# The first batch element's output of a two-layer mixture kernel: turned by VectorE in 32 by 32 blocks in place of TensorE turns

## The chip, the cores and the metric

One core of a Trainium2 chip runs the whole program. The metric is the device time of one execution in microseconds (us), as the median of several runs.

## The reference

The input `x` has two batch elements of 1024 tokens by 256 features, in float32. Two residual layers follow one another:

```python
x = x + layer0(x, itok_gate, ...)   # three shared dense relu layers, two chosen experts, a softmax gate
x = x + layer1(x, itok_part, ...)   # gelu(x @ fc1.T + b1), then @ fc2.T (192 columns) beside one chosen expert (64 columns)
```

Both layers go from 256 features up to 1024 and back down to 256. What the change touches is only the last step: the result stands in the kernel feature by token, and the output must be token by feature.

## The kernel before, in words

TensorE does all products with one side split in a high and a low part, so that one product is three matmuls of 128x128 by 128x512 (lines 655 to 658: high by high, high by low, low by high). An up projection of one step takes seven such products (a Strassen scheme, `PRODUCTS` on line 56), the down projection of a step eight. The work runs in 12 passes (`PASSES`, line 41) of four steps each, 48 iterations `it` from 0 to 47. Passes 10 and 11 (iterations 40 to 47) are layer 1 for batch element 0 and for batch element 1. In iteration `it` TensorE does the down products of step `it` between the up products of step `it + 1`, in an order written out by hand:

```python
up(it+1,"P1") down(it,"11",0) up(it+1,"P6") down(it,"11",1) up(it+1,"P2") down(it,"21",0) up(it+1,"P7") down(it,"21",1)
up(it+1,"P5") down(it,"22",0) up(it+1,"P4") down(it,"22",1) up(it+1,"P3") down(it,"12",0) down(it,"12",1)
```

That is 15 products, 45 matmuls, an iteration. Iteration 47 has only the eight down products. ScalarE applies gelu to the sums (line 881), writes the high parts (line 890) and saves the first product (line 863). VectorE makes the sums (`total`, line 1125: U2, U3, 22, 21 and 12 for each step) and the low parts (`low`, line 1136). Each engine runs its own list in order and waits on semaphores.

The output of layer 1 is collected in `mix[:, tile, k, :]`, 128 features by 512 tokens: two tiles `t` of tokens and two halves `k` of the features for each batch element. VectorE's `take_out` (line 1152) writes it there: for batch element 0 in iterations 43 (`t` = 0) and 44 (`t` = 1), for batch element 1 at the end.

From there to the output, before the change, for piece `n` = 2t + k of batch element `b`:

- `turn_y(b, n)` on TensorE (lines 763 to 773): four transposes of 128x128 against the identity into the PSUM bank `aux_ps`. For `b` = 0, pieces 0 and 1 stand in iteration 45 and pieces 2 and 3 in iteration 46, each time one behind `down(it, "21", 1)` and one behind `up(it+1, "P3")` (lines 825 to 828 and 836 to 839). For `b` = 1 the first stands within iteration 47 (line 844) and three behind it (line 847).
- `y_copy(b, n)` on ScalarE (lines 967 to 976): `aux_ps` into `nat_y`, which is the weight staging buffer `stage_up`, free by then. Since all turns go through the one bank `aux_ps`, each turn waits for the copy ahead of it (`y_rows`).
- `store(b, n)` on SP, the DMA queue (lines 452 to 459): one DMA of 256 KB, in runs of 512 bytes.

The end is a wait of SP for all stores (line 515).

A transpose of 32 by 32 blocks stands in the kernel already, in the other direction: batch element 1 of `x` comes in through 16 DMAs of 64 KB in runs of 128 bytes (`load_x`, line 321), and VectorE turns it (`x_back_turn`, line 1298).

Of the kernel before, what the change touches and what calls it, by code (L numbers as in the profile page):

```python
# [5 lines left out]
def residual_moe_program(nc, x, itok_gate, itok_part, expert_wi, expert_wo, share_wi, share_wo, gate_vecs,  # L6
# [16 lines left out]
    B, S, D = x.shape  # L23
# [5 lines left out]
    T = 512  # L29
    TB = S // T  # L30
    DK = D // P
    NF = F // P
    J = NF // 2
    SHARPNESS = 10.0
    REST = SHARED - P
    Q = 32
    NQ = P // Q
# [10 lines left out]
    L1_SET = NSETS - 1  # L48
    L1_PASS = FIRST_PASS[L1_SET]
# [22 lines left out]
    LOW_DVE = [[X_T1, X_T2, X_T3, X_T4], [X_B11, X_B21, X_B22, X_T2, X_T1], [X_T3, X_T4], [X_T2, X_T3, X_B22]]  # L72
    LOW_POOL = [[], [X_T3, X_T4], [X_B11, X_B21, X_T1, X_B22, X_T2],
                [X_B11, X_T1, X_B21, X_T4]]
# [24 lines left out]
    def set_count(m, j):  # L99

        return J * m + 1 + (j if m else [1, 2, 3, 0].index(j))
# [5 lines left out]
    with ctx:  # L107
# [3 lines left out]
        def sem(name):  # L111
            return ctx.enter_context(nc.semaphore(name))
# [15 lines left out]
        mix = sb("mix", [P, B * TB, DK, T])  # L128
# [41 lines left out]
        def half(j, i):  # L170
            return stage_up[:, j, 4 * i:4 * i + 4, :].rearrange("p s c -> p (s c)")
# [45 lines left out]
        out_stored = sem("out_stored")  # L217
# [11 lines left out]
        x_ready = [sem(f"x_ready{q}") for q in range(4)]  # L229
# [32 lines left out]
        mix_part = sem("mix_part")  # L262
        mix_step = sem("mix_step")
        y_turned = sem("y_turned")
        y_rows = sem("y_rows")

        GATE_STEPS = 5
# [21 lines left out]
        def evacuated(t, p):  # L289
            return p + 1  # L290

        @block.sync
        def _(sp):
# [152 lines left out]
            def hold(p, t):  # L446
# [2 lines left out]
                sp.dma_start(held[i, b, t], spill[:, DK * t:DK * (t + 1), :].rearrange("p k n -> p (k n)"))\  # L449
                    .then_inc(held_out[t], 16)  # L450

            def store(b, n):
                t, k = divmod(n, DK)
                cols = slice(k * P, (k + 1) * P)
                out_rows = out.rearrange("b (n p) d -> p (b n) d", p=P)
                tile = TB * b + t
                sp.wait_ge(y_rows, 4 * b + n + 1)
                sp.dma_start(out_rows[:, 4 * tile:4 * tile + 4, cols], nat_y[:, tile, :, cols])\
                    .then_inc(out_stored, 16)

            for it in range(NS):
                p, j = divmod(it, J)
                if j == 0 and p and PASSES[p - 1][2] == "share":
                    hold(p - 1, 1)
                if it == 1:
                    keep_x(1)
                    sp.wait_ge(wu_ready, set_count(0, 1))
                    load_pair(1, *source(1))
                    sp.wait_ge(wd_ready, dn_count(0, 0))
                    load_pair_down(0, *source(1))  # L470
                if it - 1 in UP_SPLIT and UP_SPLIT[it - 1][0] < L1_SET:
                    m, n = UP_SPLIT[it - 1]
                    sp.wait_ge(wu_ready, set_count(m, n))
                    if m + 1 < L1_SET:
                        load_pair(n, *source(m + 1))
                    else:
                        load_turned(n)
                if it - 1 in DN_SPLIT and DN_SPLIT[it - 1][0] < L1_SET:
                    m, n = DN_SPLIT[it - 1]
                    sp.wait_ge(wd_ready, dn_count(m, n))  # L480
                    if m + 1 < L1_SET:
                        load_pair_down(n, *source(m + 1))
                    else:
                        load_turned_down(n)
                if it == 7:
                    keep_x(0)
                if it in KEEP_AT:
                    keep_turned(KEEP_AT.index(it))
                if it in RAW_AT:
                    load_raw(RAW_AT.index(it))  # L490
                if it == 28:
                    load_back(0, 0)
                if it == 30:
                    load_back(0, 1)
                if it == 32:
                    load_back(0, 3)
                if it == 33:
                    load_back(0, 2)
                if it == 35:
                    load_back(1, 0)  # L500
                if it == 38:
                    load_back(1, 3)
                if it == 39:
                    load_back(1, 1)
                    load_back(1, 2)
                if it == 40:
                    load_rows()
                if j == J - 1 and PASSES[p][2] == "share":
                    hold(p, 0)
                if it in (46, 47):  # L510
                    for n in range(2):
                        store(0, 2 * (it - 46) + n)
            for n in range(4):
                store(1, n)
            sp.wait_ge(out_stored, 16 * 4 * B)


        @block.gpsimd
# [135 lines left out]
        def _(pe):  # L654
# [108 lines left out]
            def turn_y(b, n):  # L763
                t, k = divmod(n, DK)
                pe.wait_ge(out_taken[t], evacuated(t, L1_PASS + b))
                if b or n:
                    pe.wait_ge(y_rows, 4 * b + n)
                else:
                    pe.wait_ge(mix_step, 4 * B)
                for j in range(T // P):  # L770
                    cols = slice(j * P, (j + 1) * P)
                    mm = pe.transpose(aux_ps[:, cols], mix[:, TB * b + t, k, cols], ident[:, :])  # L772
                mm.then_inc(y_turned, 1)
# [35 lines left out]
            for it in range(NS):  # L809
                if it == X_STEP[3] - 1:  # L810
                    last_operands(it)
                    continue
                up(it + 1, "P1")
                if it == 40:
                    gate_second(1)
                down(it, "11", 0)
                up(it + 1, "P6")
                down(it, "11", 1)
                up(it + 1, "P2")
                down(it, "21", 0)  # L820
                up(it + 1, "P7")
                if it == 28:
                    gate_first(0)
                down(it, "21", 1)
                if it == 45:
                    turn_y(0, 0)
                if it == 46:
                    turn_y(0, 2)
                up(it + 1, "P5")
                down(it, "22", 0)  # L830
                up(it + 1, "P4")
                if it == 28:
                    gate_second(0)
                down(it, "22", 1)
                up(it + 1, "P3")
                if it == 45:
                    turn_y(0, 1)
                if it == 46:
                    turn_y(0, 3)
                down(it, "12", 0)  # L840
                if it == 39:
                    gate_first(1)
                if it == NS - 1:
                    turn_y(1, 0)
                down(it, "12", 1)
# [4 lines left out]
        def _(act):  # L850
# [115 lines left out]

            def y_copy(b, n):
                t, k = divmod(n, DK)
                if b == 0 and n == 0:
                    act.wait_ge(wu_ready, set_count(L1_SET, J - 1))  # L970
                    act.wait_ge(x_ready[3], len(LOW_DVE[3]))
                    act.wait_ge(x_ready_pool[3], len(LOW_POOL[3]))
                    act.wait_ge(mix_step, 4 * B)
                act.wait_ge(y_turned, 4 * b + n + 1)
                act.copy(nat_y[:, TB * b + t, :, k * P:(k + 1) * P],
                         aux_ps[:, :].rearrange("p (j c) -> p j c", c=P)).then_inc(y_rows, 1)

# [34 lines left out]
            for it in range(NS):  # L1012
# [53 lines left out]
                    high(s, "22")  # L1066
                if it == 41:
                    scaled(2)
                if it in (45, 46):
                    y_copy(0, 2 * (it - 45))  # L1070
                if s < NS:
                    high(s, "21")
                if it == 1:
# [18 lines left out]
                    third(1, 3)  # L1092
                if it == 42:
                    x_highs(3, X_T2, X_T3, X_B22)
                if it in (45, 46):
                    y_copy(0, 2 * (it - 45) + 1)
            for n in range(4):
                y_copy(1, n)

# [2 lines left out]
        def _(dve):  # L1102
# [192 lines left out]
            def x_back_turn(t, k):  # L1295
                if k == 0:
                    dve.wait_ge(x_blocks[t], 16 * DK * NQ)
                dve.transpose(spill[:, DK * t + k, :], mix[:, TB + t, k, :]).then_inc(x_back, 1)

            def turn(j):  # L1300
                if j:
                    dve.wait_ge(turned_out[0], 16 * min(j, J))
                    dve.wait_ge(turned_out[1], 16 * j)
                if j < J:
                    dve.wait_ge(raw_in[0], 16 * NQ * DK * (j + 1))
                    dve.transpose(back[:, 2, :], back[:, 0, :]).then_inc(turned, 1)
                    dve.wait_ge(raw_in[1], 16 * NQ * 4 * (j + 1))
                else:
                    dve.wait_ge(raw_in[1], 16 * NQ * (4 * J + DJ - SJ))
                dve.transpose(back[:, 3, :], back[:, 1, :]).then_inc(turned, 1)  # L1310
# [18 lines left out]
            for it in range(NS):  # L1329
# [81 lines left out]
                    x_lows(3, X_T2, X_T3)  # L1411
                if it in TURN_AT:
                    turn(TURN_AT.index(it))
            take_out(NP - 1, 1)


# [24 lines left out]
```

## Time and profile before

| what | value |
|---|---|
| median of 3 runs | 518.1 us (517.31 to 519.04) |
| the profiled execution, whole | 518.1 us |
| its span, first to last instruction | 516.2 us |
| TensorE (PE) busy | 98% of the span |
| VectorE (DVE) busy | 67% |
| ScalarE (ACT) busy | 49% |
| GpSimd (POOL) busy | 41% |
| mean granted TensorE clock | 0.996 |

The span is read off the trace; the 1.9 us beside it are start and end of the execution outside its instructions. The shares are means over the whole span: what counts for this change is what happens in the last 36 us.

### The profile page before, as it was taken

Reading aid. Unit: us, or ns where it says so; the run is one execution under the profiler, and the core shown is the slowest. Engines: PE = TensorE matmul, PEld = TensorE weight load, DVE = VectorE, ACT = ScalarE, POOL = GpSimd, SP = SyncE. Lnnn points to the kernel's source line nnn. Section 1 sums busy time; section 2 is a strip of 40 time slices with the busy share of each in tenths; the row PEclk is TensorE's granted clock in tenths of the full one; section 3 lists DMA queues with packets and bytes.
Section 4 is the critical chain, followed back from the end, with each engine's and each line's share of the span. In section 5 each row is a group of like instructions: output and inputs, shape, how many; then the busy total and the mean of one; then the engine's idle time right before and its main releaser. Section 6 shows DMA issues by size and latency. Waiting matters only on the chain.

```text
span 516.2 us, 6858 instructions
## 1 busy us (share of the span) xinstructions
PE 507.0 (98%) x2243; PEld 416.6 (81%) x2243; DVE 345.4 (67%) x539; ACT 252.7 (49%) x432; POOL 213.6 (41%) x238
## 2 busy tenths in 40 slices
PE   8999999999999999999999999999999999999996
PEld 6788888888888888888888888888888887877884
DVE  3898665566566666566576566776766578897652
ACT  4645334622433454444343244464455468875662
POOL 2966026430015446534632003457677752761000
PEclk9999999999999999999999999999999999999998
DMA  8752202242322433432120023318331340000023
GB/s 262 146 183 63 83 20 79 113 94 63 72 93 76 108 124 78 125 88 77 45 78 22 0 83 102 124 46 279 104 101 43 126 160 0 1 0 2 0 62 102
DMA packets 63720, 44.26 MB, mean 86 GB/s; under 512 B 33732, under 2 KB 55236, under 8 KB 63684
## 3 DMA queue, kind: packets, MB, share of 16 engines
q1 hardware_dynamic: 63124, 43.29, 28.1%
q10 hardware_dynamic: 560, 0.52, 0.3%
q8 instruction: 18, 0.29, 0.2%
q14 instruction: 18, 0.15, 0.1%
HBM read 30.95 MB, written 12.85 MB: 85 GB/s over the span
## 4 chain that ended last, share of the span: by engine, by line
PE 91%; DVE 4%; ACT 2%; DMA 1%; issue 1%; POOL 0%; DVEq 0%; SPq 0%; ACTq 0%
PE out_ps L658 16%; PE out_ps L657 16%; PE out_ps L656 16%; PE up_ps L656 14%; PE up_ps L658 14%; PE up_ps L657 14%; DMA mix<-in_x_dram 1%; PE aux_ps L772 1%; DVE hid_lo L1136 1%; DVE up_ps L1125 1%; PE out_ps L759 1%; ACT up_ps L881 1%; DVE x_lo L1268 0%; ACT hid_hi L890 0%; DVE x_lo L1277 0%
## 5 line engine op out<-in xcount | busy, mean ns | idle before, releaser
L888 ACT ACTIVATE hid_hi<-up_ps 128x512 fp32r<-128x512 f32 x159 | 95.4, 600 | 132.3 <-DVE up_ps L1125 100.3
L656 PE MATMUL out_ps<-hid_hi,wd_hi 128*128 128x512 f32 x384 | 150.1, 391 | 0.0
L534 POOL TENSOR_TENSOR wu_lo<-stage_up,wu_hi 128x896 fp32r<-128x896 f32 x32 | 68.1, 2128 | 197.3 <-ACT wu_hi L898 197.3
L658 PE MATMUL out_ps<-hid_hi,wd_lo 128*128 128x512 f32 x384 | 149.5, 389 | 0.0
L657 PE MATMUL out_ps<-hid_lo,wd_hi 128*128 128x512 f32 x384 | 149.5, 389 | 0.0
L1125 DVE TENSOR_TENSOR up_ps<-up_ps,u 128x512 f32<-128x512 f32 x141 | 98.4, 699 | 57.4 <-PE up_ps L658 53.8
L656 PE MATMUL up_ps<-x_hi,wu_hi 128*128 128x512 f32 x335 | 131.5, 392 | 1.8 <-POOL x_lo L572 1.1
L658 PE MATMUL up_ps<-x_hi,wu_lo 128*128 128x512 f32 x335 | 130.4, 389 | 0.0
L657 PE MATMUL up_ps<-x_lo,wu_hi 128*128 128x512 f32 x335 | 130.4, 389 | 0.0
L1133 DVE SCALAR_TENSOR_TENSOR hid_lo<-up_ps,hid_hi 128x512 fp32r<-128x512 f32 x159 | 108.5, 682 | 23.6 <-ACT hid_hi L888 23.6
L658 PEld LDWEIGHTS out_ps<-hid_hi,wd_lo 128*128 128x128 f32 x384 | 72.1, 188 | 15.0
L657 PEld LDWEIGHTS out_ps<-hid_lo,wd_hi 128*128 128x128 f32 x384 | 72.1, 188 | 14.9
L656 PEld LDWEIGHTS out_ps<-hid_hi,wd_hi 128*128 128x128 f32 x384 | 72.1, 188 | 14.8
L656 PEld LDWEIGHTS up_ps<-x_hi,wu_hi 128*128 128x128 f32 x335 | 63.0, 188 | 17.6 <-issue 2.5
L1125 DVE TENSOR_TENSOR u<-up_ps,p_copy 128x512 f32<-128x512 f32 x47 | 32.4, 689 | 61.5 <-PE up_ps L658 54.3
L658 PEld LDWEIGHTS up_ps<-x_hi,wu_lo 128*128 128x128 f32 x335 | 62.9, 188 | 13.0
L657 PEld LDWEIGHTS up_ps<-x_lo,wu_hi 128*128 128x128 f32 x335 | 63.0, 188 | 12.6
L863 ACT COPY p_copy<-up_ps 128x512 f32<-128x512 f32 x47 | 27.6, 588 | 79.2 <-PE up_ps L658 79.1
L540 POOL TENSOR_TENSOR wd_lo<-stage_dn,wd_hi 128x512 fp32r<-128x512 f32 x32 | 41.4, 1294 | 26.6 <-ACT wd_hi L905 26.6
L1125 DVE TENSOR_TENSOR u<-up_ps,u 128x512 f32<-128x512 f32 x47 | 32.4, 689 | 6.6 <-PE up_ps L658 5.5
L898 ACT CAST wu_hi<-stage_up 128x896 fp32r<-128x896 f32 x32 | 30.3, 947 | 3.8 <-POOL stage_up L530 3.8
L881 ACT ACTIVATE up_ps<-up_ps,b 128x512 f32<-128x512 f32 x32 | 21.3, 665 | 19.3 <-DVE up_ps L1125 13.5
(121 smaller groups left out, 333.0 us busy)
## 6 DMA issues: line engine op xcount, KB each, us to landing
held_share<-spill SPq DMA_DIRECT2D x12, 512.0 KB, 2.8
stage_up<-in_L_cond_expert_wi_dram SPq DMA_DIRECT2D x32, 128.0 KB, 2.6
stage_dn<-in_L_cond_expert_wo_dram SPq DMA_DIRECT2D x16, 256.0 KB, 3.0
back<-held_share SPq DMA_DIRECT2D x12, 256.0 KB, 3.7
stage_up<-in_L_cond_share_wi_dram SPq DMA_DIRECT2D x22, 128.0 KB, 3.6
stage_dn<-in_L_cond_share_wo_dram SPq DMA_DIRECT2D x11, 256.0 KB, 3.9
out_dram<-stage_up SPq DMA_DIRECT2D x8, 256.0 KB, 2.3
spill<-held_share SPq DMA_DIRECT2D x6, 256.0 KB, 3.6
```

The source lines that it names most:

```text
L534: pool.tensor_tensor(wu_lo[:, j, :, :], stage_up[:, j, 1:8, :], wu_hi[:, j, :, :].bitcast(f32), ALU.subtract).then_inc(wu_ready, 1)
L540: pool.tensor_tensor(wd_lo[:, fs, :], stage_dn[:, fs, :], wd_hi[:, fs, :].bitcast(f32), ALU.subtract).then_inc(wd_ready, 1)
L656: pe.matmul(ps, hi_w, hi_m, start=start, stop=False, skip_group_check=True)
L657: pe.matmul(ps, hi_w, lo_m, start=False, stop=False, skip_group_check=True)
L658: return pe.matmul(ps, lo_w, hi_m, start=False, stop=stop, skip_group_check=True)
L759: mm = pe.transpose(out_ps[t][k][:, j * P:(j + 1) * P], nat_x[:, t, j, k * P:(k + 1) * P], ident[:, :])
L863: act.copy(p1_copy[:, :], up_ps[0][:, :]).then_inc(p1_saved, 1)
L881: act.activation(src, src, ACT.Gelu, bias=b1[:, f:f + 1]).then_inc(gelu_done, 1)
L888: act.activation(dst, src, ACT.Relu).then_inc(hi_done, 1)
L898: act.copy(wu_hi[:, j, :, :], stage_up[:, j, 1:8, :]).then_inc(wu_hi_done, 1)
L1125: dve.tensor_tensor(out_[:, :], ps[:, :], other[:, :], ALU.add).then_inc(sum_done, 1)
L1133: dve.scalar_tensor_tensor(out=hid_lo[:, n, :], in0=src[:, :], scalar=0.0, in1=hi, op0=ALU.max, op1=ALU.subtract).then_inc(hid_ready, 1)
```

## The change

The output of batch element 0 no longer goes through TensorE, `aux_ps` and ScalarE. VectorE turns each of the four pieces (128 by 512) in blocks of 32 by 32 straight from `mix` into `stage_up`, two pieces at the end of its list of iteration 44 and two at the end of iteration 45. A block-wise turn leaves the blocks in place, so that the store has to put them where they belong: each piece is stored by four DMAs of 64 KB, one for each 32 partitions, in runs of 128 bytes. Batch element 1 goes as before.

```diff
+            def store_blocks(n):
+                t, k = divmod(n, DK)
+                dst = out[0, t * T:(t + 1) * T, :].rearrange("(j i) (k q c) -> i j k q c", i=Q, k=DK, q=NQ)
+                sp.wait_ge(y_back, n + 1)
+                for q in range(NQ):
+                    src = half(t, k)[q * Q:(q + 1) * Q, :].rearrange("i (j c) -> i j c", c=Q)
+                    sp.dma_start(dst[:, :, k, q, :], src).then_inc(out_stored, 16)
...
                 if it in (46, 47):
                     for n in range(2):
-                        store(0, 2 * (it - 46) + n)
+                        store_blocks(2 * (it - 46) + n)
...
-            sp.wait_ge(out_stored, 16 * 4 * B)
+            sp.wait_ge(out_stored, 16 * 4 * (NQ + 1))
...
             def turn_y(b, n):
-                if b or n:
-                    pe.wait_ge(y_rows, 4 * b + n)
+                if n:
+                    pe.wait_ge(y_rows, n)
...
                 down(it, "21", 1)
-                if it == 45:
-                    turn_y(0, 0)
-                if it == 46:
-                    turn_y(0, 2)
...
                 up(it + 1, "P3")
-                if it == 45:
-                    turn_y(0, 1)
-                if it == 46:
-                    turn_y(0, 3)
...
             def y_copy(b, n):
-                if b == 0 and n == 0:
-                    act.wait_ge(wu_ready, set_count(L1_SET, J - 1))
-                    act.wait_ge(x_ready[3], len(LOW_DVE[3]))
-                    act.wait_ge(x_ready_pool[3], len(LOW_POOL[3]))
-                    act.wait_ge(mix_step, 4 * B)
-                act.wait_ge(y_turned, 4 * b + n + 1)
+                act.wait_ge(y_turned, n + 1)
...
-                if it in (45, 46):
-                    y_copy(0, 2 * (it - 45))
...
-                if it in (45, 46):
-                    y_copy(0, 2 * (it - 45) + 1)
...
+            def y_back_turn(n):
+                t, k = divmod(n, DK)
+                if n == 0:
+                    dve.wait_ge(wu_ready, set_count(L1_SET, J - 1))
+                    dve.wait_ge(mix_step, 4 * B)
+                if k == 0:
+                    dve.wait_ge(out_taken[t], evacuated(t, L1_PASS))
+                dve.transpose(half(t, k), mix[:, t, k, :]).then_inc(y_back, 1)
...
                 if it in TURN_AT:
                     turn(TURN_AT.index(it))
+                if it in (44, 45):
+                    y_back_turn(2 * (it - 44))
+                    y_back_turn(2 * (it - 44) + 1)
```

## Rows read from the trace of the kernel before

**Rows 1.** The page, its busy time of each engine.

```profile
PE 507.0 (98%) x2243; PEld 416.6 (81%) x2243; DVE 345.4 (67%) x539; ACT 252.7 (49%) x432; POOL 213.6 (41%) x238
```

**Rows 2.** What TensorE waited for from 470 to 516.2: total, times, longest.

```profile
PE aux_ps L772 <- DVE mix L1152: 0.8, 1, 0.8
PE aux_ps L772 <- ACT stage_up L975: 0.8, 1, 0.8
PE up_ps L656 <- DVE hid_lo L1136: 0.2, 1, 0.2
```

**Rows 3.** Stretches: busy PE, PEld, DVE, ACT, POOL (count); granted clock; DMA share; GB/s.

```profile
480.00:490.00 10.00, 10.00 (x47) 8.03 (x46) 5.35 (x10) 5.16 (x10) 0.46 (x1) 1.00 0.00 0
490.00:500.00 10.00, 10.00 (x49) 8.31 (x50) 4.72 (x8) 5.09 (x10) 0.00 (x0) 1.00 0.18 53
```

**Rows 4.** Timeline of TensorE: start, duration, line, tile; two of the four turns.

```profile
477.76 0.39 PE L656 MATMUL out_ps<-hid_hi,wd_hi 128*128 128x512 f32 x1
...
485.69 0.40 PE L658 MATMUL out_ps<-hid_hi,wd_lo 128*128 128x512 f32 x1
485.93 0.60 PE L772 MATMUL aux_ps<-ident,mix 128*128 128x128 f32 x4
...
486.60 0.39 PE L657 MATMUL up_ps<-x_lo,wu_hi 128*128 128x512 f32 x1
...
489.55 0.39 PE L658 MATMUL up_ps<-x_hi,wu_lo 128*128 128x512 f32 x1
489.91 0.63 PE L772 MATMUL aux_ps<-ident,mix 128*128 128x128 f32 x4
...
490.60 0.39 PE L657 MATMUL out_ps<-hid_lo,wd_hi 128*128 128x512 f32 x1
...
503.05 0.39 PE L656 MATMUL out_ps<-hid_hi,wd_hi 128*128 128x512 f32 x1
```

**Rows 5.** Timeline of ScalarE: the first of the removed copies.

```profile
489.17 0.59 ACT L975 COPY stage_up<-aux_ps 128x512 f32<-128x512 f32 x1
```

**Rows 6.** VectorE's block turns of the input: ns min/median/max, first and last start.

```profile
L1298 DVE STREAM_TRANSPOSE spill<-mix x4: 668/668/701, 26.9 to 28.7; 128x512 f32<-128x512 f32 x4
```

**Rows 7.** Timeline of VectorE around the two places; in brackets idle before, releaser.

```profile
480.01 0.69 DVE L1136 TENSOR_TENSOR hid_lo<-up_ps,hid_hi 128x512 fp32r<-128x512 f32 x1
482.78 0.69 DVE L1125 TENSOR_TENSOR u<-up_ps,p_copy 128x512 f32<-128x512 f32 x1 [2.08 <-PE up_ps L658]
...
490.98 0.69 DVE L1136 TENSOR_TENSOR hid_lo<-up_ps,hid_hi 128x512 fp32r<-128x512 f32 x1 [0.30 <-ACT hid_hi L890]
494.06 0.69 DVE L1125 TENSOR_TENSOR u<-up_ps,p_copy 128x512 f32<-128x512 f32 x1 [2.38 <-PE up_ps L658]
```

**Rows 8.** Timeline of TensorE: the product that uses the sum of 482.78.

```profile
484.56 0.39 PE L656 MATMUL up_ps<-x_hi,wu_hi 128*128 128x512 f32 x1
```

**Rows 9.** What SP's queue waited for from 470: total, times, longest.

```profile
SPq L458 <- ACT stage_up L975: 91.2, 8, 70.3
```

**Rows 10.** DMAs by line: ns to issue one (min/median/max), first and last start.

```profile
L321 SPq DMA_DIRECT2D mix<-in_x_dram x16: 487/488/1356, 7.5 to 18.1; - x16
...
L458 SPq DMA_DIRECT2D out_dram<-stage_up x8: 372/372/389, 489.8 to 513.5; - x8
```

**Rows 11.** Stretches with the 128 byte loads and with two 512 byte stores; columns as rows 3.

```profile
12.00:18.00 6.00, 5.65 (x26) 4.37 (x25) 5.97 (x9) 5.43 (x11) 5.56 (x6) 1.00 0.81 127
...
490.00:494.00 4.00, 4.00 (x20) 3.38 (x21) 1.37 (x2) 2.73 (x6) 0.00 (x0) 1.00 0.45 131
```

**Rows 12.** The chain that ended last, its tail: start, duration, what.

```profile
509.16 0.75 DVE mix L1152
...
510.62 0.67 PE aux_ps L772 x4
...
512.05 0.85 PE aux_ps L772 x4
```

**Rows 13.** A stretch near the end; columns as rows 3.

```profile
512.00:514.00 2.00, 0.84 (x4) 0.47 (x4) 0.00 (x0) 0.58 (x1) 0.00 (x0) 0.58 0.58 174
```

More of the change, by code:

```diff
@@ L264, in residual_moe_program @@
         y_turned = sem("y_turned")
+        y_back = sem("y_back")
         y_rows = sem("y_rows")
@@ L456, in store @@
                 tile = TB * b + t
-                sp.wait_ge(y_rows, 4 * b + n + 1)
+                sp.wait_ge(y_rows, n + 1)
                 sp.dma_start(out_rows[:, 4 * tile:4 * tile + 4, cols], nat_y[:, tile, :, cols])\
```

## The prediction

> **What bounds the kernel now.** I read the page first: TensorE is busy 98% of the span [rows 1], so the question is whether it is still the bound where the change is made. The list of waits for the last 46 us says so: TensorE waits 0.2 us for a low part and twice 0.8 us, both in the turns behind the last product [rows 2]. The stretches from 480 to 500 us show 10.00 busy of 10.00 at a granted clock of 1.00, the upper level of 2.4 GHz, while VectorE is busy about 5 us of ten and ScalarE as long [rows 3]. So the place is bound by TensorE's own stream, and a turn that stands in that stream costs what it delays the matmul behind it. That is read from the timeline of starts, not from durations, since matmuls overlap (each lasts 0.39 us, but one starts every 0.23 us).
>
> **What is removed from TensorE.** The undisturbed pace comes from two starts without a turn between them: 477.76 to 485.69 us, 35 matmuls, so 7.93 / 35 = 0.2266 us [rows 4]. Around the first turn the start at 485.69 and the start of the second matmul behind the turn, 486.60, are 0.91 us apart; two steps of 0.2266 would be 0.45, so the turn costs 0.46 us. The second goes from 489.55 to 490.60: 1.05 less 0.45 is 0.60 us [rows 4]. The other two repeat the pair. By these four: 2 x (0.46 + 0.60) = 2.12 us. The whole stretch is a better measure, for it includes any slower step behind a turn: from 485.69 to 503.05 there are 17.36 us [rows 4], and by the order of the products 7 remain of iteration 45 and 15 of iteration 46, which makes 66 matmuls and 67 steps, 67 x 0.2266 = 15.18 us. The difference is 2.18 us for four turns. I take 2.18; the lower end of this term is 2.12. The wait for `y_rows` ahead of a turn costs nothing of its own now, as no such wait stands among TensorE's waits except the one behind the last product [rows 2].
>
> **What is removed from ScalarE.** Four copies of 0.59 us [rows 5]. ScalarE is idle half of that stretch [rows 3], and the gelu of block 21 stood behind a copy; it comes earlier or at the same time. I cost this at nothing and count no gain: no wait of TensorE from 480 to 503 ends with ScalarE.
>
> **What is added to VectorE.** Four transposes of 128x512. The same instruction with the same shape and type ran four times at 668 to 701 ns [rows 6], so a pair takes 1.34 to 1.40 us. Each pair stands at the end of an iteration's list, ahead of the sum U2 of the next step. In iteration 44 VectorE is idle 2.08 us ahead of that U2, at the second place 2.38 us, waiting for a product of TensorE each time [rows 7]. Without the turns those products come earlier: at 482.78 nothing has moved yet; at 494.06 both turns of iteration 45 are gone, so U2 is due 1.06 us earlier, but the low part ahead of the gap comes earlier too, by at least the 0.46 us of the first turn. That leaves the second gap between 1.78 and 2.38 us. A pair of 1.40 fits in both. If it did not, U2 has a cushion: the one that starts at 482.78 ends at 483.47, and the product that needs it starts at 484.56 [rows 8], 1.09 us later. So a pair could take 2.08 + 1.09 = 3.2 us before TensorE waits at the first place, twice the measured size. Cost zero, upper bound for both pairs at the second place's tighter gap also zero with these durations. The waits in front of the new transposes are for VectorE's own earlier work (the mixture, `take_out`) and for weight splits that step 43's products have used already; none holds it.
>
> **What changes on SP.** Four issues of 0.372 us become sixteen of the shape of the loads of `x`, 0.488 us each [rows 10]: 7.8 us in place of 1.5. SP has nothing else to do there; it waited 91.2 us for ScalarE's copies, 70.3 at the first [rows 9]. The new wait is for `y_back`; behind it stand only further stores. The pieces come at about 481.3 us (480.01 + 0.6 + 0.67) and 491 us, earlier than the 489.8 of the first store now, so issuing ends near 495, while batch element 1's stores come behind products of iteration 47, which now starts at 503.05 [rows 4] and then at 500.9. Free.
>
> **What the small stores cost on the DMA engines.** There is no store in runs of 128 bytes in this trace, so I bound one. Loads in such runs: from 12 to 18 us the engines were busy 0.81 of 6 us at 127 GB/s, which is 762 KB or 372 runs for each of 16 engines: 4.86 / 372 = 13 ns a run. Stores in runs of 512 bytes: 0.45 of 4 us at 131 GB/s, 64 runs an engine: 28 ns a run [rows 11]. The new stores are 1 MB / 128 / 16 = 512 runs an engine, 6.7 us by the first price and 14.3 by the second. I take the second, which has the direction right. The first half is then through at 481.3 + 7.2 = 488.5, the second by 499, ahead of iteration 47. No cost; the ends are zero and the rival below. The Trainium skill speaks against this edit: DMA: Bandwidth & Descriptors, Specifications, gives 512 B as the least size for line rate and says that below it the engine does a read-modify-write. By that, an estimate from rows 11 with one read and one write for each run is 13 + 28 = 41 ns, and the sum would still be the same; no run here shows it yet.
>
> **The tail.** From the last product on, the chain goes through `take_out`, two turns, their copies and the last store [rows 12]; nothing of it is edited, it only moves. The clock falls in it: 0.58 from 512 to 514 us, between the levels 2.4 and 1.2 GHz [rows 13], and the last turn takes 0.85 us where the one ahead takes 0.67 [rows 12]. Where the fall comes relative to the tail may differ: 0.2 us either way.
>
> **Sum.** The profiled execution took 518.1 us, 516.2 of it span, and is at the median of the runs shown. 518.1 - 2.18 = 515.9 us.
>
> **Rivals.** (1) *Something else catches TensorE.* Without the gaps, the round from product to sum, gelu, high and low part and back has up to 0.46 to 1.06 us less time in an iteration. For it: at the change to iteration 44 TensorE does wait 0.2 us for a low part [rows 2]. Against it: iteration 44 has no turn and runs without a gap at the same order of products [rows 4], and iterations 45 and 46 would be like it, with ScalarE lighter. Half of the gain gone gives 517.0, all of it 518.1. (2) *The small stores clog the queue*, the one that ends slower. The last store is issued near 513.5 - 2.2 = 511.3 [rows 10], and from 481.3 to there the engines have 30.0 us, less 2.7 for the three row stores ahead (3 x 32 x 28 ns). The blocks delay the end from 27.3 / 512 = 53 ns a run on, about twice the 28 of rows 11; at 62 ns they end at 513.0, the last store starts 4.4 us late, and the time is 520.3; at 75 ns some 527. Against it stand both prices, far below 53; for it, that no row prices a store in such runs. (The rule of the Trainium skill's page DMA: Bandwidth & Descriptors, named above, is a mechanism for it; by the 41 ns estimated there the end would not move.) (3) *VectorE's turn is slower here*, writing beside TensorE's reads: above 3.2 us a pair, each excess goes to TensorE. At 4 us a pair that is 0.8 + 0.8, and the time is 517.5. Rows 6 are from a stretch with TensorE just as busy, so little speaks for it.
>
> **How the numbers follow.** Forecast 0.77, rival 1 0.14, rival 2 0.05, rival 3 0.04. About 0.3%, 1.55 us, is what a measurement can tell from no change: below 516.55 is faster, above 519.65 slower. The forecast stands only 0.6 us inside the bound, and the runs shown spread by 0.9 either way, so I leave 0.13 of its 0.77 to "the same", with rivals 1 and 3: faster 0.64, same 0.31, slower 0.05. The range: downward the tail's 0.2 and 0.7 of the spread, 515.0; upward half of rival 1 and the spread, 517.6. That leaves out the rest of rival 1 and rival 2.
>
> **What would show it.** In the changed profile: no gap between starts from about 470.5 to 500.9 us, every step 0.23; VectorE's four transposes at 0.67 to 0.70 us, near 480.6 and 490.3, with an idle gap left ahead of the U2 behind them; the stores in 128 byte runs through before 505 us; the last `take_out` 2.2 us earlier than at 509.16 [rows 12] and the tail as long as before. Wrong would be a new wait of TensorE for a sum or a low part in iterations 45 to 47 (rival 1 or 3), or DMA engines still busy with blocks behind 505 us (rival 2).

## The result, and the profile after

The changed kernel takes 516.05 us (median, 515.57 to 517.29), the kernel before, in the same session, 517.92; the ratio is 0.9961 with a 95% interval of 0.9953 to 0.9968. That is faster by 0.32 to 0.47%, just clear of the 0.3% that counts as a change here. The profiled execution took 515.8 us, with a span of 513.9 against 516.2.

The gain in the medians is 1.87 us (by the interval 1.7 to 2.4). In the spans it is larger: 513.8 us in the median of the changed kernel's 13 executions, 516.1 in 22 of the kernel before, taken in the session of the first experiments. What lies outside the span was 1.74 to 1.92 us in each of those 22, but 1.79 to 2.81 in the changed kernel, with a median of 2.1. Why some executions of the changed kernel end later behind their last instruction stays open; it takes some 0.3 us off the gain.

The page's busy time of each engine, answering to [rows 1]:

```profile
span 513.9 us, 6833 instructions
PE 503.7 (98%) x2227; PEld 414.6 (81%) x2227; DVE 347.6 (68%) x543; ACT 251.1 (49%) x428; POOL 214.5 (42%) x238
```

TensorE has 16 instructions fewer and VectorE four more; the share of 98% hasn't moved.

The timeline of TensorE (start, duration, line, tile), answering to [rows 4]:

```profile
477.77 0.39 PE L666 MATMUL out_ps<-hid_hi,wd_hi 128*128 128x512 f32 x1
...
485.70 0.39 PE L668 MATMUL out_ps<-hid_hi,wd_lo 128*128 128x512 f32 x1
485.93 0.39 PE L666 MATMUL up_ps<-x_hi,wu_hi 128*128 128x512 f32 x1
...
500.89 0.39 PE L666 MATMUL out_ps<-hid_hi,wd_hi 128*128 128x512 f32 x1
```

The matmul behind the one at 485.70 now follows at 485.93, one step later, where a turn stood. Up to there both kernels are 0.01 us apart; iteration 47 starts at 500.89 in place of 503.05. The stretch is 15.19 us for 67 steps, 0.2267 each: the undisturbed pace, and 2.17 us less than the 17.36 before.

What TensorE waits for from 468 us on (total, times, longest), answering to [rows 2]:

```profile
PE aux_ps L782 <- DVE mix L1145: 0.8, 1, 0.8
PE aux_ps L782 <- ACT stage_up L972: 0.8, 1, 0.8
PE up_ps L666 <- DVE hid_lo L1129: 0.2, 1, 0.2
```

The same three waits as before. The timeline of VectorE around its new work, answering to [rows 7] (in brackets the idle time before and what ended it):

```profile
480.02 0.69 DVE L1129 TENSOR_TENSOR hid_lo<-up_ps,hid_hi 128x512 fp32r<-128x512 f32 x1
480.63 1.30 DVE L1301 STREAM_TRANSPOSE stage_up<-mix 128x512 f32<-128x512 f32 x2
482.79 0.69 DVE L1118 TENSOR_TENSOR u<-up_ps,p_copy 128x512 f32<-128x512 f32 x1 [0.86 <-ACT p_copy L865]
...
490.22 0.69 DVE L1129 TENSOR_TENSOR hid_lo<-up_ps,hid_hi 128x512 fp32r<-128x512 f32 x1
490.83 1.30 DVE L1301 STREAM_TRANSPOSE stage_up<-mix 128x512 f32<-128x512 f32 x2
492.99 0.69 DVE L1118 TENSOR_TENSOR u<-up_ps,p_copy 128x512 f32<-128x512 f32 x1 [0.86 <-ACT p_copy L865]
```

Both pairs take 1.30 us and leave 0.86 idle: U2 starts at 482.79 as at 482.78 before. SP's queue (first issue, time to the last, count), and the stretches with the small stores, columns as [rows 3]:

```profile
481.36 14.37 SPq L460 DMA_DIRECT2D out_dram<-stage_up  x16
506.91 4.62 SPq L468 DMA_DIRECT2D out_dram<-stage_up  x4
```

```profile
482.00:488.00 6.00, 6.00 (x29) 4.95 (x28) 3.28 (x5) 2.95 (x6) 0.46 (x1) 1.00 0.51 87
492.00:498.00 6.00, 6.00 (x28) 4.95 (x28) 3.40 (x6) 2.75 (x6) 0.00 (x0) 1.00 0.53 89
```

From 482 to 488 us the DMA engines were busy 0.51 of 6 us, 3.06 us, for 87 GB/s x 6 us = 522 KB, that is 255 runs of 128 bytes an engine: 12 ns a run. They are done with them before 498 us. The chain's tail, answering to [rows 12]:

```profile
507.00 0.75 DVE mix L1145
...
508.46 0.67 PE aux_ps L782 x4
...
509.88 0.64 PE aux_ps L782 x4
510.52 0.02 issue
510.55 0.59 ACT stage_up L972
```

`take_out` starts 2.16 us earlier than at 509.16, and the last turn takes 0.64 in place of 0.85: in this execution the clock fell only behind it (granted 1.00 up to 512 us, 0.76 from there to the end). 2.16 + 0.21 = 2.37 us, against 2.3 between the spans.

### The profile page after: what moved, and what is told of

Read it like the earlier page. It is cut to its first block, busy times and chain, and to the rows that moved or that the text cites. A ratio compares the mean times of both kernels' runs of the same rounds, so it can differ in the third digit from the quotient of the medians.

```text
span 513.9 us, 6833 instructions
## 1 busy us (share of the span) xinstructions
PE 503.7 (98%) x2227; PEld 414.6 (81%) x2227; DVE 347.6 (68%) x543; ACT 251.1 (49%) x428; POOL 214.5 (42%) x238
## 4 chain that ended last, share of the span: by engine, by line
PE 92%; DVE 3%; ACT 2%; DMA 1%; issue 1%; SPq 0%; POOL 0%; DVEq 0%
PE out_ps L666 16%; PE out_ps L668 16%; PE out_ps L667 16%; PE up_ps L666 14%; PE up_ps L668 14%; PE up_ps L667 14%; DMA mix<-in_x_dram 1%; DVE hid_lo L1129 1%; DVE up_ps L1118 1%; ACT up_ps L883 1%; ACT hid_hi L892 0%; PE aux_ps L782 0%; PE out_ps L769 0%; SPq L310 0%; DVE u L1118 0%
```

## The experiments

All are compared with the kernel before, on one chip with it in each session (its medians were 517.93, 517.98 and 518.04). The theory: the gain is TensorE's own time for the turns, all else is covered. The rivals: it is ScalarE's copies and the waits on them; or VectorE or the small stores take back something that is hidden. A time of the changed kernel in this section is that of the result, 516.05.

**The turns put back, alone.**

```diff
+                if it in (45, 46):
+                    turn_only(2 * (it - 45))        # behind down(it, "21", 1): four transposes into aux_ps
...
+                if it in (45, 46):
+                    turn_only(2 * (it - 45) + 1)    # behind up(it + 1, "P3")
```

> The changed kernel (median 516.05 us) with the 16 transposes of batch element 0 put back into TensorE's stream at their old four places, into the same bank aux_ps, but with no copy by ScalarE, no wait between turns and with VectorE's turns and the small stores kept. Their result in aux_ps is used by nobody. Theory (the gain is TensorE's own time for the turns, 2.12 to 2.18 us, and nothing else is worth anything): 518.1 to 518.3, the same as the kernel before within 0.3. Rival A (the gain is the chain through ScalarE's copies and the one bank): 516.0 to 516.4. Rival B (VectorE's turns and the small stores take something back that the trace hides): above 518.6.

Measured: 517.63 us, ratio 0.9993 (0.9984 to 1.0002). Rival A is out as the main cause: the turns alone bring most of it back, so that by time this run can't be told from the kernel before. But it lies 0.5 below what the theory expected. Its timeline of TensorE:

```profile
485.55 0.39 PE L668 MATMUL out_ps<-hid_hi,wd_lo 128*128 128x512 f32 x1
485.78 0.60 PE L792 MATMUL aux_ps<-ident,mix 128*128 128x128 f32 x4
...
489.41 0.39 PE L668 MATMUL up_ps<-x_hi,wu_lo 128*128 128x512 f32 x1
489.65 0.60 PE L792 MATMUL aux_ps<-ident,mix 128*128 128x128 f32 x4
...
502.63 0.40 PE L666 MATMUL out_ps<-hid_hi,wd_hi 128*128 128x512 f32 x1
```

485.55 to 502.63 is 17.08 us where the kernel before has 17.36. And the second turn follows the matmul ahead of it by 0.24 us, not by the 0.36 (489.55 to 489.91) of [rows 4]. So about 0.28 us of the 2.17 weren't the turns themselves.

**Turns and copies put back, with the waits between them.** This was made to settle that.

```diff
             def turn_only(n):
+                if n:
+                    pe.wait_ge(spare_done, n)       # the copy ahead
...
+            def spare_copy(n):
+                act.wait_ge(spare_turned, n + 1)
+                act.copy(home[:, n, :], aux_ps[:, :]).then_inc(spare_done, 1)
```

> The changed kernel with batch element 0's turns and ScalarE's copies both put back at their old places, with the old waits between them (each turn waits for the copy ahead of it), VectorE's turns and the small stores kept. In the run with the turns alone the stretch from the matmul ahead of the first turn to the start of iteration 47 took 17.08 us (485.55 to 502.63) and not 17.36, with no wait in it. Theory: the 0.28 us are the second and the fourth turn waiting for a copy, so the stretch takes 17.36 again, the steps from the matmul ahead of these two turns to the turn are 0.32 to 0.36 us and not 0.24, and the time is 517.9 to 518.2. Rival (the turns cost less for another reason): 17.1 and 517.6 as with the turns alone.

Measured: 518.05 us, ratio 1.0002 (0.9993 to 1.0011). TensorE and ScalarE in its timelines:

```profile
485.89 0.39 PE L670 MATMUL out_ps<-hid_hi,wd_lo 128*128 128x512 f32 x1
...
489.77 0.39 PE L670 MATMUL up_ps<-x_hi,wu_lo 128*128 128x512 f32 x1
490.11 0.63 PE L797 MATMUL aux_ps<-ident,mix 128*128 128x128 f32 x4
...
503.24 0.39 PE L668 MATMUL out_ps<-hid_hi,wd_hi 128*128 128x512 f32 x1
```

```profile
489.37 0.59 ACT L998 COPY home<-aux_ps 128x512 f32<-128x512 f32 x1
```

The stretch is 17.35 us again, the second turn stands 0.34 behind its matmul, and it starts 0.15 us after the copy's end (489.37 + 0.59 = 489.96). The kernel before shows the same at both places: the second turn starts at 489.91 [rows 4], 0.15 behind the end of the copy ahead of it (489.17 + 0.59 = 489.76 [rows 5]). For the fourth turn, ScalarE and TensorE in the timelines of the kernel before:

```profile
500.45 0.59 ACT L975 COPY stage_up<-aux_ps 128x512 f32<-128x512 f32 x1
```

```profile
500.87 0.39 PE L658 MATMUL up_ps<-x_hi,wu_lo 128*128 128x512 f32 x1
501.19 0.63 PE L772 MATMUL aux_ps<-ident,mix 128*128 128x128 f32 x4
```

It starts 0.32 behind its matmul and again 0.15 behind the copy's end (500.45 + 0.59 = 501.04). In the tail, where the wait for the copy is plain, the turn stands 0.14 behind it (509.15 + 0.59 to 509.88 above). So the kernel before did wait for `y_rows`, in two of four turns. Its list of waits doesn't show it [rows 2], because that list counts idle time, and the matmul ahead was still draining (0.39 us from 489.55) while the turn was held. This run also holds VectorE's turns and the small stores beside all that the kernel before does, and comes to its time: together they cost nothing that can be measured (the interval leaves at most 0.6 us).

**The copies put back, alone.**

```diff
+                if it in (45, 46):
+                    spare_copy(2 * (it - 45))       # and the odd one behind high(s, "21")
```

> The changed kernel with ScalarE's four copies of 128x512 out of aux_ps put back at their old places (into a spare buffer, not stored), without the turns. Theory: ScalarE is off the path, 516.0 to 516.3. Rival A (the copies delay the gelu of block 21 and so TensorE): 0.48 us a copy, 1.9 together, about 517.9.

Measured: 515.98 us, ratio 0.9967 (0.9955 to 0.9979). ScalarE's 2.4 us of copies are worth nothing by themselves; they cost only through the wait above.

**The block turns done twice, and three times.**

```diff
+                for r in range(1):                  # 2 for three times
+                    dve.transpose(home[:, 2 * r + k, :], mix[:, t, k, :])
                 dve.transpose(half(t, k), mix[:, t, k, :]).then_inc(y_back, 1)
```

> The changed kernel with each of VectorE's block turns done twice (the extra one into a spare buffer), so that a pair takes 2.6 us. The idle time that it fills is 2.16 us (1.30 + 0.86), so U2 starts 0.44 late, and behind it lies a cushion of 1.09 us before TensorE needs it. Theory: 516.0 to 516.2. Rival (no cushion, what exceeds the gap is paid): two times 0.44, 516.9.

> As the doubled one with each block turn done three times: a pair takes 3.9 us, U2 starts 1.74 late. Theory with the cushion of 1.09: 0.65 at each of the two places, 517.3. Rival without a cushion: 1.74 twice, 519.5. Rival that U2 is not on the path at all: 516.0.

Measured: 515.96 us (ratio 0.9958, 0.9945 to 0.9972) and 517.68 us (0.9993, 0.9984 to 1.0002). Twice, VectorE and TensorE in the timelines (all starts of this execution are 0.41 us later than the changed kernel's from ahead of the turns on):

```profile
483.44 0.66 DVE L1118 TENSOR_TENSOR u<-up_ps,p_copy 128x512 f32<-128x512 f32 x1
```

```profile
484.75 0.39 PE L668 MATMUL out_ps<-hid_hi,wd_lo 128*128 128x512 f32 x1
484.98 0.39 PE L666 MATMUL up_ps<-x_hi,wu_hi 128*128 128x512 f32 x1
```

The pair took 2.41 us in place of 2.6, so U2 comes only 0.24 late and not 0.44 (483.44 - 0.41 against 482.79). The product that needs it follows after a plain step of 0.23: twice is free, and the cushion exists. At 0.24 the rival would give 516.5, which the time alone hardly rules out; the step does. Three times, VectorE and TensorE in the timelines:

```profile
484.22 0.65 DVE L1118 TENSOR_TENSOR u<-up_ps,p_copy 128x512 f32<-128x512 f32 x1
```

```profile
484.35 0.39 PE L668 MATMUL out_ps<-hid_hi,wd_lo 128*128 128x512 f32 x1
484.93 0.50 PE L666 MATMUL up_ps<-x_hi,wu_hi 128*128 128x512 f32 x1 [0.19 <-DVE u L1118]
485.26 0.40 PE L667 MATMUL up_ps<-x_lo,wu_hi 128*128 128x512 f32 x1
...
501.91 0.39 PE L666 MATMUL out_ps<-hid_hi,wd_hi 128*128 128x512 f32 x1
```

U2 starts 1.43 us late (turns back to back start every 0.6 us, so the three-fold pair took 3.6, not 3.9), and TensorE is held 0.35 us (0.58 less a step of 0.23): 1.43 - 0.35 = 1.08, the cushion read off [rows 8]. Iteration 47 starts at 501.91, 1.02 us later than in the changed kernel; the median is 1.6 us higher. The profile has its other 0.9 us behind the last store, whose landing varies from execution to execution (SP waited 2.8 us for it, 1.9 in the changed kernel). The spans of the eleven executions fall into two groups: 514.7 to 515.0 five times, 1.0 us over the changed kernel's 513.8 and as much as TensorE lost, and 515.8 to 516.5 six times. What makes the second group stays open, and with it why the median is 0.6 above TensorE's loss.

**The small stores last.**

```diff
-                if it in (46, 47):
-                    for n in range(2):
-                        store_blocks(2 * (it - 46) + n)
             for n in range(4):
                 store(1, n)
+            for n in range(4):
+                store_blocks(n)
```

> The changed kernel with the 16 small stores of batch element 0 issued last of all, behind batch element 1's four, in place of early. Theory (they are free only because they are early; late they cost SP's issue time, 16 x 0.49 = 7.8 us, less 0.4 for the shorter landing of 1.9 in place of 2.3): 523.5. Rival 2 of the prediction in its weaker form (a 128 byte run costs the DMA engines the 28 ns of a 512 byte run or more): 512 x 28 ns = 14.3 us, 530. Rival (a queue that takes them beside the others): 516 to 517.

Measured: 524.35 us, ratio 1.0123 (1.0107 to 1.0138). SP's queue:

```profile
506.80 5.08 SPq L468 DMA_DIRECT2D out_dram<-stage_up  x4
511.93 8.75 SPq L460 DMA_DIRECT2D out_dram<-stage_up  x16
```

The stretch with them, columns as [rows 3]:

```profile
512.00:522.50 10.50, 0.00 (x0) 0.00 (x0) 0.00 (x0) 0.00 (x0) 0.00 (x0) 0.50 0.68 125
```

16 issues in 8.75 us, 0.55 each, some more than the 0.49 expected, while the DMA engines are busy only 0.68 of the stretch. So without cover the small stores cost SP's issue and not the DMA engines' price for a run: 8.75 us, less 0.5 for the shorter landing (SP waited 1.4 us for it, 1.9 in the changed kernel), against the 8.3 by which the time is longer than the changed kernel's.

**The edit carried further.** First to two pieces of batch element 1, then the same with a second bank for the last turn, then to all four.

```diff
+                if it == NS - 1:
+                    y_back_turn(4)
+                    y_back_turn(5)
...
+            for n in (4, 5):                        # all four: range(4, 8), and no turn, copy or row store
+                store_blocks(n)
+            for n in (2, 3):
                 store(1, n)
...
+                bank = aux_ps if n == 2 else up_ps[0]   # second kernel only
```

> The changed kernel with the edit carried to the first two pieces of batch element 1 as well: VectorE turns them between its two last take_outs, where it is idle 1.78 us, SP stores them in 8 small DMAs, and TensorE's turn in iteration 47 and the one behind it are gone. Theory: the turn inside iteration 47 costs 0.46 us on TensorE's path, so 515.5 to 515.7. Rival (SP, 8 x 0.49 us from 505 on, is still issuing when the row stores come): 516.0 or more.

> As the one with the second half, and the last turn goes into a free PSUM bank, so that it needn't wait for the copy ahead of it. Theory: the last copy starts 0.48 us behind the one ahead and not 1.40, 0.92 us less, so 514.6 to 514.9. Rival (SP's queue of small stores is the end): no change against the one with the second half.

> The changed kernel with all eight pieces turned by VectorE and stored in runs of 128 bytes, no turn and no copy left. Theory (at the end nothing covers SP's issues): last take_out ends near 507.9, 8 stores of 0.49 us follow the 8 ahead of them from 509.2 to 513.1, landing 1.9 later at 515.0 in place of 513.9, so about 517.1. Rival (turning through TensorE is the longer tail): 514.0 to 515.5.

Measured: 516.39 us (ratio 0.9972, 0.9962 to 0.9981), 516.35 (0.9966, 0.9954 to 0.9978) and 518.26 (1.0006, 0.9997 to 1.0015). The first missed the theory and met the rival: it is no faster than the changed kernel. Its queue, and its two row stores:

```profile
506.44 4.12 SPq L461 DMA_DIRECT2D out_dram<-stage_up  x8
510.60 1.08 SPq L469 DMA_DIRECT2D out_dram<-stage_up  x2
```

```profile
L469 SPq DMA_DIRECT2D out_dram<-stage_up x2: 513/518/522, 510.6 to 511.2; - x2
...
DMA to landing us min/median/max: 2.5/2.7/2.8
```

The eight small issues end at 510.56, so that the row store whose copy ends at 509.72 (509.13 + 0.59) goes out at 510.60; both issue in 0.52 and land in 2.7 us where the changed kernel's took 0.38 and 2.3. What TensorE saved is lost there.

The second kernel missed its theory too, and settles whether the copies or the queue end last. Its last copy, and its queue:

```profile
509.30 0.59 ACT L972 COPY stage_up<-up_ps 128x512 f32<-128x512 f32 x1
```

```profile
506.13 4.11 SPq L461 DMA_DIRECT2D out_dram<-stage_up  x8
510.28 1.05 SPq L469 DMA_DIRECT2D out_dram<-stage_up  x2
```

The last copy starts 0.48 us behind the one ahead, as expected, and both are done at 509.89; but the row stores go out only when the small issues end, at 510.24, and the time hasn't changed. The queue is the end.

With all four pieces SP issues the last 16 small stores from 506.4 to 514.8 us, 0.53 each, back to the time of before and 1.2 above what was expected: I had let the first of them start a microsecond too early, and taken 0.49 for each.

**A tail without these waits.** A bank for each of batch element 1's turns, and the last `take_out`s release them one by one; then the same with two pieces by blocks, their small stores split over ScalarE's and SP's queues.

```diff
-                if n:
-                    pe.wait_ge(y_rows, n)
+                if n:
+                    pe.wait_ge(hid_ready, 4 * NS)   # the up_ps banks are free
+                bank = ([aux_ps] + up_ps)[n]
...
+                    if p == NP - 1 and t == 1:
+                        op.then_inc(last_taken, 1)  # turn (t = 1, k) waits for k + 1
...
+            store_blocks_act(4)                     # second kernel: ScalarE's queue; SP: store_blocks(5)
```

> The changed kernel with its tail unlocked: batch element 1's four turns go to four PSUM banks in place of one, so that none waits for a copy, and the last two take_outs release their turns one by one. Nothing is added to SP. Theory: in the changed kernel's tail the copy ahead of the last turn (0.59 and 0.14) and the second take_out ahead of the third turn (0.67) are on the chain; without them the last copy starts near 509.0 and not 510.55, 514.5 to 515.0. Rival (the row stores, issued closer together, land later by as much): 516.

> As the unlocked tail, and VectorE turns batch element 1's first two pieces too, as in the run with the second half, but with the 8 small stores split over two queues (four issued by ScalarE, which is idle there, four by SP). Theory (in the run with the second half SP's 8 issues of 0.52 us pushed the row stores back, 506.4 to 510.6): they are through by 509, TensorE saves another 0.46, and the time is 514.0 to 514.6, below the unlocked tail alone. Rival (the small runs hold the DMA engines, at 0.7 of their time, while the row stores want them): no faster than the unlocked tail alone, 514.6 to 515.5.

Measured: 515.22 us (ratio 0.9954, 0.9940 to 0.9968), 0.2 above its range, and 514.04 us (0.9925, 0.9912 to 0.9939), in its range and faster than both kernels. By these intervals the first can't be told from the changed kernel (0.9953 to 0.9968). Its spans, 512.6 to 513.5, do lie below the changed kernel's 513.6 and more; but 2.6 us lie outside them in the median, 1.8 in the second kernel. The second kernel's queues in the timeline, ScalarE's first:

```profile
505.94 2.14 ACTq L981 DMA_DIRECT2D out_dram<-stage_up  x4
...
506.53 2.00 SPq L462 DMA_DIRECT2D out_dram<-stage_up  x4
...
508.13 1.09 ACT L971 COPY stage_up<-up_ps 128x512 f32<-128x512 f32 x2 [6.44 <-PE up_ps L783]
508.74 0.97 SPq L470 DMA_DIRECT2D out_dram<-stage_up  x2
```

Both small queues are through by 508.6 and the row stores start at 508.74, 1.9 us earlier than with one queue: 1.0 of it since the copy ahead of them ends at 508.72 in place of 509.72, and 0.9 since no small issue holds them behind it. What the second queue is worth by itself isn't shown, as no run has it without the unlocked tail.

## Why the prediction came out

- *TensorE's stream is the bound, and the turns delay it by 2.18 us.* Shown: 2.17 in the trace, back by 1.90 with the turns alone and in full with turns, copies and waits. The number came out of start times over the whole stretch; a sum of durations (16 x 0.273 us, the median of the kernel before's records) would have given 4.4.
- *The wait for `y_rows` costs nothing of its own.* Wrong. It is about 0.28 us of those 2.17, at the second and the fourth turn. The prediction read its absence from a list that counts idle time only; the 0.46 and 0.60 us that it had measured for the two kinds of turn held the difference, and it didn't ask where it came from. For the same reason *no wait of TensorE ends with ScalarE* was wrong, and ScalarE's copies did cost something as they stood. The sum wasn't hurt, since the wait went with the turns: a stretch measured from end to end holds what the reading of its parts missed.
- *VectorE's pairs are free.* Shown: 1.30 us each (1.34 to 1.40 forecast), gaps of 2.16 us, the second within its 1.78 to 2.38, and the cushion of 1.09 as 1.08 in the three-fold run. Rival 3's limit of 3.2 us a pair was about right: 3.6 us cost TensorE 0.46 us at the first place (484.35 to 485.26 less two steps: the 0.35 that it is held, and a slower step behind it).
- *The small stores are free.* Right, with more room than forecast: 12 ns a run, next to the 13 of the loads, while 28, the price of a 512 byte store, was taken. Rival 2 (from 53 ns) was far off. By bytes small runs do run slower, 128 / 12 = 10.7 against 512 / 28 = 18 bytes per ns for an engine. The Trainium skill's page DMA: Bandwidth & Descriptors, Specifications, gives 512 B as the least size for line rate, and these two rates agree with that. The read-modify-write that it names below that size would have made some 41 ns a run by the prediction's estimate, and the stretches with the small stores show no cost of that size.
- *Rival 1*, something else catching TensorE: no new wait, as iteration 44 had promised.
- *The sum.* 515.9 forecast, 516.05 measured. The number lies closer than the gain does: 2.18 forecast, 1.87 in the medians. The 518.1 that it was taken from lies 0.2 above the median of 517.92, and the time outside the span, left at 1.9, grew by some 0.3; that these two partly cancel is luck. The tail gained 0.2 in the profiled execution, one of the ends that the prediction had given it. The upper end of the range, half of rival 1 and 0.7 of spread, adds up to 517.7 and not to 517.6.

## What to carry to other kernels

Price an instruction in a bound engine's stream by the starts of its neighbours against the undisturbed pace, and when two of a kind differ (0.46 and 0.60 us), look for a wait that the list of waits can't show because the pipeline is still draining. A replacement that is dearer in total (16 small stores for four, four more VectorE instructions) is free as long as each part lies in a gap that was measured; the same stores cost 8.3 us where nothing covers SP's issues. Carrying a good edit further needs the count again at the new place, and there it was the issuing queue that ended last: freeing the last turn from its wait changed nothing.

## What the runs showed of the hardware

- Stores from SBUF to HBM in runs of 128 bytes took 12 ns a run on a DMA engine (3.06 us busy for 255 runs in the changed kernel), no more than the 13 of loads in such runs.
- VectorE's block turns of 128x512 in float32 start every 0.6 us back to back, though each is shown with 0.67 (481.66, 482.25 and 482.85 us in the run with each done twice).
- Issues of small stores follow one another on SP every 0.52 to 0.55 us (8 in 4.12, 16 in 8.75), and row stores issued right behind small ones took 0.51 to 0.52 in place of 0.38 to issue and 2.7 in place of 2.3 to land.
- A turn of TensorE that waited for ScalarE's copy started 0.14 to 0.15 us behind the copy's end, in the kernel before and in the run with turns and copies put back.
